# One table of stage positions for each engine, in place of one table for all five, in a two-layer model on one core

## What was changed

Each engine gets a table of its own (SP is the sync engine, which issues the transfers). Layer 1's list, the stages' contents, the matmuls and the transfers stay the same. An engine issues only the stages for which it has a function. Some waits that stood at the end of a stage move to the start of the stage that needs them, and a wait on the state scan stands ahead of the layer norm. The hunks left out give each of the other engines its own table in the same way.

```diff
--- before.py
+++ after.py
@@ -46,19 +46,24 @@
 G_LAG, Q_LAG, S_LAG, K_LAG = 1, 3, 2, 5
 
 
-PLAN = ((-12, "load"), (-6, "dd"), (1, "loadx"), (2, "tanh"), (4, "lerp"), (7, "lerp2 vr"),
-        (11, "vre kw kwe"), (13, "g"), (14, "ge"), (15, "selq.0"), (20, "selq.1"), (22, "gq"), (23, "gqe"),
-        (24, "kv.0 gk"), (25, "gke small smalle ax.0"), (26, "scan.0 axe.0"), (27, "s.0 ax.1 axe.1"),
-        (28, "se.0"), (29, "kv.1 prod.0"), (30, "scan.1 s.1"), (32, "ax.2 axe.2"), (33, "se.1"),
-        (34, "s.2 ax.3"), (35, "axe.3 se.2"), (36, "s.3 se.3"), (37, "wsum.0 prod.1"), (38, "soft.0"),
-        (40, "soft.1"), (41, "shift.0"), (43, "kv.2"), (45, "shift.1 exp"), (51, "sums.0"), (53, "wsum.1"),
-        (55, "sums.1"), (59, "norm"), (60, "ptn"), (61, "ptne pt.0 pte.0 scan.2 vw.0 vwe.0"),
-        (63, "o.0 pt.1 oe.0 pte.1 vw.1 kv.3 vwe.1"), (64, "o.1 pt.2 oe.1"), (66, "prod.2 scan.3"),
-        (67, "pte.2 vw.2"), (68, "wsum.2"), (70, "prod.3 vwe.2"), (71, "wsum.3"),
-        (72, "o.2 pt.3 oe.2 pte.3 gn1"), (73, "gnsq gn2 root.0"), (74, "root.1"), (75, "root.2"),
-        (76, "vw.3"), (78, "gn3 vwe.3"), (80, "o.3"), (85, "selT"), (86, "yT yTe"), (88, "att"),
-        (89, "base x0 oe.3"), (90, "scat join"), (92, "ln"), (94, "xT"), (96, "xTe"), (99, "gates"),
-        (101, "rank.1"), (104, "rank.2 rank.3"), (105, "rank.4 sig"))
+PLAN = {
+    "SP": ((-127, "load"), (0, "vre kwe loadx wsum.0 wsum.1 wsum.3")),
+    "ACT": ((-16, "tanh"), (1, "lerp lerp2 vre kwe ge gqe gke"), (12, "smalle"), (15, "axe.0 axe.1 axe.2"),
+        (30, "axe.3"), (45, "exp"), (60, "ptne"), (62, "pte.0"), (64, "oe.0"), (70, "pte.1 oe.1"), (71, "pte.2"),
+        (73, "oe.2"), (74, "pte.3"), (79, "oe.3"), (82, "yTe"), (95, "xTe"), (111, "gates")),
+    "POOL": ((-37, "dd"), (-13, "lerp"), (5, "lerp2"), (6, "kwe"), (21, "kv.0"), (24, "kv.1 prod.0 prod.1"),
+        (54, "norm"), (65, "kv.2"), (67, "kv.3 prod.2 prod.3 gnsq gn3 base")),
+    "PE": ((-14, "dd"), (5, "vr"), (9, "kw"), (11, "g"), (18, "gq"), (20, "gk"), (21, "small ax.0"),
+        (23, "s.0 ax.1"), (26, "s.1 ax.2"), (28, "s.2"), (29, "ax.3"), (32, "s.3"), (50, "wsum.0"),
+        (62, "ptn pt.0"), (64, "vw.0 wsum.1"), (66, "o.0 pt.1"), (71, "vw.1 wsum.2"),
+        (72, "o.1 pt.2 vw.2 wsum.3"), (73, "o.2 pt.3"), (74, "vw.3"), (76, "o.3"), (80, "yT"), (90, "att scat"),
+        (94, "xT"), (105, "gates")),
+    "DVE": ((-1, "lerp"), (13, "ge selq.0"), (16, "selq.1"), (19, "gqe"), (22, "smalle"), (25, "se.0"),
+        (26, "scan.0"), (28, "se.1"), (29, "scan.1 se.2"), (32, "se.3"), (39, "soft.0"), (41, "soft.1"),
+        (42, "shift.0"), (45, "shift.1"), (49, "sums.0"), (56, "sums.1"), (65, "vwe.0"), (66, "scan.2"),
+        (71, "scan.3 vwe.1 vwe.2 gn1"), (73, "gn2"), (74, "root.0 root.1 vwe.3"), (75, "root.2"), (88, "selT"),
+        (90, "x0 join"), (92, "ln"), (107, "gates"), (113, "rank.1"), (115, "rank.2 rank.3 rank.4 sig")),
+}
 
 
 A_KNOTS = ((0.0, 2.5), (0.438, 56.0), (0.458, 60.0), (1.0, 106.0))
...
@@ -194,28 +199,28 @@
     return out
 
 
-def body_stages():
+def body_stages(eng):
 
 
     l1 = [s for _, s in l1_slots()]
     at = []
-    for n, names in PLAN:
+    for n, names in PLAN[eng]:
         for name in names.split():
             kind, *k = name.split(".")
             at.append((n, (kind,) + tuple(int(v) for v in k)))
-    assert sorted(s for _, s in at) == sorted(s for _, s in l0_slots())
-    out = [(i * len(l1) + n, 1, ("l1", i) + s) for i in range(B) for n, s in enumerate(l1)]
-    out += [(i * len(l1) + n, 0, ("l0", i + 1) + s) for i in range(B - 1) for n, s in at]
-    out = [u for _, _, u in sorted(out, key=lambda u: u[0:2])]
+    out = [(i * len(l1) + n, 1, 0, ("l1", i) + s) for i in range(B) for n, s in enumerate(l1)]
+    out += [(i * len(l1) + n, 0, i, ("l0", i + 1) + s) for i in range(B - 1) for n, s in at]
+    out = [u for *_, u in sorted(out, key=lambda u: u[0:3])]
 
     place = {u: n for n, u in enumerate(out)}
+    order = {"PE": ((("l1", -1, "chunk", NCHUNK - 1), ("l0", 0, "xT")), (("l0", 0, "gates"), ("l1", 0, "emb"))),
+             "DVE": ((("l1", -1, "state"), ("l0", 0, "ln")), (("l0", 0, "sig"), ("l1", 0, "emb")),
+                     (("l1", -1, "chunk", NCHUNK - 1 + G_LAG), ("l0", 0, "gates"))),
+             "POOL": ((("l0", -1, "base"), ("l0", 0, "dd")),)}
     for b in range(1, B):
-        for old, new in ((("l1", b - 1, "state"), ("l0", b, "ln")), (("l1", b - 1, "chunk", NCHUNK - 1), ("l0", b, "xT")),
-                         (("l1", b - 1, "chunk", NCHUNK - 1 + G_LAG), ("l0", b, "gates")), (("l0", b, "sig"), ("l1", b, "emb"))):
-            assert place[old] < place[new], (old, new)
-        if b > 1:
-            for u in (("load",), ("dd",), ("loadx",), ("kv", 0)):
-                assert max(place[("l0", b - 1, "join")], place[("l0", b - 1, "sig")]) < place[("l0", b) + u]
+        for old, new in order.get(eng, ()):
+            old, new = (u[0:1] + (b + u[1],) + u[2:] for u in (old, new))
+            assert old[1] == 0 and old[0] == "l0" or place[old] < place[new], (old, new)
     return out
...
@@ -531,9 +536,9 @@
             eng.wait_ge(sem_, at(sem_) + base + 1)
             eng.tensor_scalar(y[:, 0:n].bitcast(I32), w[:, 0:n].bitcast(I32), -1.0, float(MAGIC),
                               ALU.mult, ALU.add).then_inc(sem_, 1)
-            eng.wait_ge(sem_, at(sem_) + base + 2)
 
         def newton_step(eng, y, v, w, n, sem_, base, k):
+            eng.wait_ge(sem_, at(sem_) + base + 3 * k + 2)
             eng.scalar_tensor_tensor(out=w[:, 0:n], in0=y[:, 0:n], scalar=-0.5, in1=y[:, 0:n],
                                      op0=ALU.mult, op1=ALU.mult).then_inc(sem_, 1)
             eng.wait_ge(sem_, at(sem_) + base + 3 * k + 3)
...
@@ -541,7 +546,6 @@
             eng.wait_ge(sem_, at(sem_) + base + 3 * k + 4)
             eng.scalar_tensor_tensor(out=y[:, 0:n], in0=w[:, 0:n], scalar=1.5, in1=y[:, 0:n],
                                      op0=ALU.add, op1=ALU.mult).then_inc(sem_, 1)
-            eng.wait_ge(sem_, at(sem_) + base + 3 * k + 5)
 
         def all_meet(eng):
...
@@ -564,7 +568,7 @@
                     now[0] = s[1]
                     f(*s[3:])
 
-        FIRST, BODY = first_stages(), body_stages()
+        FIRST = first_stages()
 
 
         @block.sync
...
@@ -674,7 +678,7 @@
             run({**st, ("p", "picked"): p_picked}, FIRST)
             sp.wait_ge(p_ld2, 16 * len(loads2))
             sp.wait_ge(first_end, 4)
-            run(st, BODY)
+            run(st, body_stages("SP"))
             sp.wait_ge(next_xT, 16 * B)
             sp.wait_ge(out_sent, 16 * B)
...
@@ -1356,6 +1360,7 @@
                 dve.wait_ge(p_nt, n0 + 1)
                 newton(dve, ly[:, ts], lv[:, ts], lw[:, ts], len(tiles), p_nt, n0 + 1)
                 n0 += 1 + NEWTON
+                dve.wait_ge(p_nt, n0)
                 for n in tiles:
                     xt = batch(n // NT)[:, n % NT * D:(n % NT + 1) * D]
                     dve.tensor_scalar(xt, xt, mv[:, n, 0:1], ly[:, n:n + 1], ALU.subtract, ALU.mult).then_inc(p_xn, 1)
...
@@ -1546,6 +1551,7 @@
                 newton_step(dve, ya, va, wa, n, gn, 4, k)
                 if k < 2:
                     return
+                dve.wait_ge(gn, at(gn) + 4 + NEWTON)
                 c3 = th[:, :].rearrange("p (n k) -> p n k", k=ADH)
                 dve.tensor_tensor(c3, c3, ya[:, :].unsqueeze(2).broadcast_to((P, n, ADH)), ALU.mult).then_inc(gn, 1)
...
@@ -1570,6 +1576,8 @@
             def l0_ln():
 
                 dve.wait_ge(x1_new, at(x1_new) + 1)
+                if now[0] > 0:
+                    dve.wait_ge(st_ready, at(st_ready))
                 for t in range(NT):
                     last = dve.bn_stats(stats[:, t, :], xr[:, t, :])
                 last.then_inc(ln_s, 1)
...
@@ -1581,6 +1589,7 @@
                 dve.tensor_scalar(lv[:, 0:NT], mv[:, 0:NT, 1], LN_EPS, None, ALU.add).then_inc(ln_s, 1)
                 dve.wait_ge(ln_s, at(ln_s) + 3)
                 newton(dve, ly, lv, lw, NT, ln_s, 3)
+                dve.wait_ge(ln_s, at(ln_s) + 3 + NEWTON)
                 for t in range(NT):
                     last = dve.tensor_scalar(xn2[:, t, :], xr[:, t, :], mv[:, t, 0:1], ly[:, t:t + 1],
                                              ALU.subtract, ALU.mult)
...
@@ -1630,7 +1639,6 @@
                 dve.tensor_tensor(g4[:, :, 0, :], g4[:, :, 0, :], m4[:, :, 0, :], ALU.mult).then_inc(gates_ready, 1)
                 dve.scalar_tensor_tensor(out=g4[:, :, 1, :], in0=g4[:, :, 1, :], scalar=SCALE, in1=m4[:, :, 1, :],
                                          op0=ALU.mult, op1=ALU.mult).then_inc(gates_ready, 1)
-                dve.wait_ge(gates_ready, at(gates_ready) + 2)
 
             def l1_emb():
                 dve.tensor_copy(wins[:, :].rearrange("p (t n) -> p t n", t=NT),
...
@@ -1655,7 +1663,6 @@
                 dve.wait_ge(sc_s, at(sc_s) + 2)
                 dve.wait_ge(*TB.was_read("si"))
```

(11 more changed lines are left out.)

## The program it belongs to

```python
x = L0_attn_x                                  # (8, 512, 128)
xn = _layernorm(x)
x = x + _L0_attn_ref(xn, ...) + _L0_ffn_ref(xn, ...)
#   _L0_attn_ref: tanh/sigmoid token shift ("lerp"), five projections, a decaying scan over
#                 time for 16 heads of 8, group norm, silu gate, output projection
#   _L0_ffn_ref:  4 groups each pick 128 query and 64 key tokens (top_k), attend with 8 heads,
#                 scatter the result back and average it
xn = _layernorm(x)
x = x + _L1_attn_ref(xn, ...) + _L1_ffn_ref(xn, ...)
#   _L1_attn_ref: linear embedding and a gated scan of 8 states
#   _L1_ffn_ref, per batch (b, t = 512 tokens), H=8 heads, E=5 experts, DH=64, K=3:
ss = jax.nn.sigmoid(x @ Ws).reshape(b, t, H, E)
sd = jax.nn.sigmoid(x @ Wd).reshape(b, t, H, E)
ms, md = _topk_mask(ss, K), _topk_mask(sd, K)
q = einsum('bthed,bthe->bhtd', (x @ Wq), sd * md)
k = einsum('bthed,bthe->bhtd', k5, ss * ms)
v = einsum('bthed,bthe->bhtd', v5, ss * ms)
attn = softmax(einsum('bhid,bhjd->bhij', q * scale, k))
out = einsum('bhij,bhjd->bihd', attn, v)
o5 = einsum('bthd,dm->bthm', out, Wo)
return einsum('bthem,bthe->btm', o5, md)
```

## The kernel as it stood

| | |
|---|---|
| time, median of 3 | 1723.4 us (1721.4 to 1725.57) |
| profiled execution: its time, its span | 1722.44 us, 1720.8 us |
| TensorE matmuls (PE) busy | 1547.3 us, 90% |
| VectorE (DVE) busy | 1184.0 us, 69% |
| GpSimd (POOL) busy | 821.3 us, 48% |
| ScalarE (ACT) busy | 562.7 us, 33% |
| DMA queue of most bytes | 14.2% of 16 engines' span |
| mean granted TensorE clock | 0.948 |

### Its profile

The page is one execution under the profiler, slowest core; times in us unless marked ns, Lnnn a source line. Parts: engine busy times, 40 slices in busy tenths (PEclk is TensorE's granted clock), DMA queues, the critical chain, the costliest instruction groups (busy, mean ns, idle before and its releaser), DMA issues.

```text
span 1720.8 us, 23133 instructions
## 1 busy us (share of the span) xinstructions
PE 1547.3 (90%) x8562; PEld 969.0 (56%) x8562; DVE 1184.0 (69%) x2074; ACT 562.7 (33%) x1229; POOL 821.3 (48%) x505
## 2 busy tenths in 40 slices
PE   4786799979999799988999799988999799996998
PEld 1464365655566465654666455664656555664555
DVE  6763777677767678576776778576776778666644
ACT  1221213532154312532145311542135321451154
POOL 0332466327752468326653368425663276522622
PEclk9586899999999999999999999999999999998999
DMA  8520311002100201003110021002110021000000
GB/s 287 169 52 23 80 25 56 2 7 74 50 32 1 58 23 50 32 1 80 25 56 2 15 66 49 32 1 80 25 56 1 7 74 50 25 1 7 1 1 7
DMA packets 36063, 72.30 MB, mean 42 GB/s; under 512 B 6017, under 2 KB 19538, under 8 KB 34290
## 3 DMA queue, kind: packets, MB, share of 16 engines
q1 hardware_dynamic: 35954, 70.84, 14.2%
HBM read 59.88 MB, written 10.94 MB: 41 GB/s over the span
## 4 chain that ended last, share of the span: by engine, by line
PE 77%; DVE 15%; POOL 3%; issue 2%; SPq 1%; ACT 1%; DMA 1%; DVEq 0%; ACTq 0%; POOLq 0%
PE bank L1218 22%; PE bank L1252 13%; PE bank L1274 6%; PE bank L1259 6%; PE bank L1232 4%; PE bank L1117 3%; PE bank L1090 2%; PE bank L1175 2%; PE bank L1166 2%; PE bank L1184 2%; PE bank L1124 2%; PE bank L1135 2%; POOL yg L555 1%; PE bank L1300 1%; DVE rk L1617 1%
## 5 line engine op out<-in xcount | busy, mean ns | idle before, releaser
L1218 PE MATMUL bank<-wqkv_s,x2T 128*128 128x512 f32 x960 | 464.6, 606 | 5.6 <-DVE yg L1684 5.6
L1252 PE MATMUL bank<-kz,qT 128*128 128x512 f32 x512 | 280.5, 630 | 43.1 <-ACT pr L958 41.1
L555 POOL TENSOR_TENSOR yg<-oo,wins 128x1280 f32<-128x1280 f32 x56 | 141.3, 2541 | 366.9 <-DVE oo L1732 366.9
L1706 DVE TENSOR_REDUCE nmax<-bank 128x1 f32<-128x512 f32 x256 | 174.8, 685 | 145.2 <-PE bank L1252 142.5
L1684 DVE TENSOR_TENSOR yg<-bank,sg 128x512 f32<-128x512 f32 x336 | 224.8, 684 | 69.8 <-PE bank L1232 38.9
L1218 PEld LDWEIGHTS bank<-wqkv_s,x2T 128*128 128x128 f32 x960 | 171.4, 195 | 150.6 <-issue 123.0
L852 ACT ACTIVATE pt<-bank 128x512 f32<-128x512 f32 x256 | 152.9, 597 | 240.6 <-PE bank L1259 239.3
L958 ACT ACTIVATE pr<-bank,nmax 128x512 f32<-128x512 f32 x256 | 175.2, 684 | 107.4 <-DVE nmax L1706 105.4
L1259 PEld LDWEIGHTS bank<-ident,pr 128*128 128x128 f32 x1024 | 132.5, 146 | 132.2 <-issue 126.3
L795 POOL TENSOR_TENSOR vv<-vv,yg 128x512 f32<-128x512 f32 x88 | 129.4, 1470 | 112.5 <-DVE yg L1684 106.3
L1259 PE MATMUL bank<-ident,pr 128*128 128x128 f32 x1024 | 158.9, 281 | 0.0
(11 more groups left out here) (246 smaller groups left out, 2303.1 us busy)
## 6 DMA issues: line engine op xcount, KB each, us to landing
vb<-v_scratch SPq DMA_DIRECT2D x32, 512.0 KB, 4.5
rb<-r_scratch SPq DMA_DIRECT2D x32, 512.0 KB, 6.4
rb<-pos_scratch SPq DMA_DIRECT2D x8, 1024.0 KB, 4.3
wqkv_s<-in_wqkv_dram SPq DMA_DIRECT2D x1, 3840.0 KB, 11.8
xT_scratch<-ax SPq DMA_DIRECT2D x9, 256.0 KB, 2.1
xTp<-xT_scratch SPq DMA_DIRECT2D x9, 256.0 KB, 10.1
v_scratch<-vb SPq DMA_DIRECT2D x8, 256.0 KB, 2.0
r_scratch<-rb SPq DMA_DIRECT2D x8, 256.0 KB, 2.2
```

The costliest lines, as they stand in the source:

```text
L555: eng.tensor_tensor(yg[:, :].rearrange("p (h e d) -> p h e d", h=H, e=E)[:, hs], oo[:, 0, :].rearrange("p (h d) -> p h d", h=H)[:, hs].uns ...
L1218: pe.matmul(bk[:, :], x2T[:, t * P:(t + 1) * P], wqkv_s[:, kind, e, :], start=True, stop=True)\
L1252: pe.matmul(bk[:, :], qT[:, h // 2, t * P:(t + 1) * P], kz[:, h % 2, h // 2, :], start=True, stop=True)\
L1706: dve.tensor_reduce(nmax[:, a:a + 1], YB.bank(f"s{a}")[:, :], X, ALU.max, negate=True)\
```

## A guess before measuring

The prediction took TensorE, busy 90% of the span, to bound the kernel, with its idle time and lost clock to be won. Sum: 1723.4 - 52 + 7 - 7 = 1671 us, range 1648 to 1698 us.

## Timing with the edit

Faster: a run takes 3.7% less time than it did.

The kernel after takes 1657.92 us, the median of 4 runs (1655.01 to 1663.43), against 1722.4 us for the kernel before on the same chip: a ratio of 0.9627, 95% interval 0.9595 to 0.966. That is about 64 us less; the prediction was 1671 us with a range of 1648 to 1698 us.

A forecast was written before the change was run, and what follows sets the result against it.

The forecast's parts named there:

- took 7 back: Tail of each batch: ranks and the lerp's part now stand ahead of the first gated chunk, costing 1 us a batch.
- The first term: VectorE's expert ranks, moved behind the last row maximum: 5.2 + 2.2 = 7.4 us a batch saved, 52 us over seven.
- 2.2 us a batch of regained clock: TensorE behind the exponential wait, at clock 0.50 and 0.54: half of 1.40 and 3.00 us of work saved at full clock.
- the block's own work: VectorE's ranks ahead of the row maximum: 2.37, 2.47 and 2.06 us, one block of 6.9 us, mostly falling into idle time later.
- The term for the other engines: Stages other engines reach in better order, such as GpSimd's lerp and TensorE's projections: about 1 us a batch, 7 us gained.

## Review

### Why the prediction was near the time but wrong in its parts

**The sum.** The kernel was forecast 52 us faster and became 64 us faster, 1657.92 us, inside the range. The parts do not bear it out. The forecast gave 52 us to the later place of the expert ranks on VectorE (the stages that make the top-3 masks for the next batch), took 7 back, and gave 7 to all other moved stages. Measured, each taken out of the new kernel alone, the ranks give 23 us and the stages around the lerp 41. The first term was 22 us too large and the last 34 too small; that they nearly cancel in the sum is luck.

**The main cause.** 41 of the 64 us come from the first stages of the next batch's layer 0: its lerp (the token shift) and its projections, which each engine now has at a place of its own. With the lerp stages of all engines put back into the new kernel, it took 1699.2 us, a ratio to the kernel before of 0.9865 where the new kernel has 0.9627. TensorE was idle 22.2 us longer and busy 20.9 us longer for the same matmuls, at a mean clock of 0.952 in place of 0.963.

Before, VectorE ran the lerp as its place in the common table said, behind two gated chunks:

```profile
382.33 0.29 DVE L1745 TENSOR_TENSOR x<-x,bank 128x128 f32<-128x128 f32 x1 [5.24 <-PE bank L1313]
...
385.80 0.69 DVE L1684 TENSOR_TENSOR yg<-bank,sg 128x512 f32<-128x512 f32 x1 [0.17 <-PE bank L1218]
386.41 0.68 DVE L1414 SCALAR_TENSOR_TENSOR th<-th,dif 128x512 f32<-128x512 f32 x1
```

The 5.24 us in brackets are idle time of VectorE before that addition. VectorE alone could not have used them for the lerp, since the lerp reads ScalarE's tanh, and the common table had that late too (place 2). It ended at 386.05 us:

```profile
385.42 0.63 ACT L858 ACTIVATE th<-th 128x512 f32<-128x512 f32 x1
```

In the new kernel ScalarE has done the tanh of this batch by 359.9 us and VectorE starts the lerp at 368.38 us. GpSimd waited for the lerp and TensorE for GpSimd, 22.3 us in total before and 4.6 us after. With VectorE's one entry put back in the new kernel it took 1679.7 us, 18 of the 41. With GpSimd's entries put back as well it took 1711.0 us, 49. Most of this further loss was no wait: TensorE was busy 23.8 us longer for the same matmuls, at a mean clock of 0.949 in place of 0.962.

**The ranks: mechanism right, size wrong.** The forecast said that the ranks stood ahead of the row maximum, that TensorE waited 5.2 us for it in each of seven batches, and that its clock fell to 0.50 and 0.54 behind that. Put behind the maximum, the ranks hold up neither: the wait went from 41.1 to 4.8 us, and in the stretches of the new tail the clock is 1.00. With only the ranks put back the kernel took 1682.0 us, 23 us more and not the 45 that the forecast's terms make, though the full 41.1 us of waits had returned. Two terms failed. The forecast gave back 1 us a batch, 7 us in all; but with the ranks late, TensorE waits for VectorE's last output additions, 9.2 + 8.8 us in total, and those waits are not there with the ranks early. And it took 2.2 us a batch of regained clock, 15 us in the sum; in the profiled runs the late ranks cut TensorE's busy time by 8.8 us with the lerp stages early (1531.3 to 1522.5 us). With the lerp stages at their old places the kernel with late ranks had 1543.4 us, only 3.9 less than the 1547.3 us before: in five of its seven batches the clock fell again, once in the tail and once behind the gap in front of the projections.

**A place just behind the last maximum was not enough.** In the old table with the ranks at place 105, right behind that maximum, the kernel gained 9 us (1714.7 us, ratio 0.9948, 0.9932 to 0.9965). The block now held up the additions for the third output tile, and TensorE waited 34.8 us in total for them, 5.0 at the longest. The new table has the ranks behind those additions as well.

**What made the block long was not seen.** The forecast read 2.37, 2.47 and 2.06 us of the ranks as the block's own work. The first two of these instructions take 0.3 to 0.4 us where GpSimd is idle. With GpSimd's two mask products beside them cut to 64 columns, which leaves out part of the computation, they took 0.45 and 0.54 us and the old kernel 1688.4 us, 35 us less, with no stage moved. The Trainium skill states this in "SBUF — State Buffer", section "Who interferes with whom": a VectorE instruction with two inputs in SBUF contends with a GpSimd instruction that reads SBUF, and so does one that runs in a two-port mode, as tensor_scalar can; the second to issue is blocked until the first has ended. By that rule, the traces agree: both instructions start while GpSimd's two products run, from 357.03 to 361.84 us, and the second ends 0.3 us behind them. In the new kernel a part remains: the first rank addition still takes 2.55 us, beside the mask product of the fourth tile.

**The term for the other engines.** For all stages that other engines reach in better order, the lerp among them, the forecast had 1 us a batch. This was the largest miss, 7 us for 41. The forecast had the stretch from 388 to 391 us before it, with TensorE busy 0.68 of 3 us at a clock of 1.00; that is this very gap, in which TensorE waits 2.3 us for GpSimd's lerp, and the forecast used it as a reason for a loss.

**Does it need a table for each engine?** That is not shown in general, but the one common order with both moves that was tried falls short. With both groups of stages moved inside the one table the kernel took 1702.9 us, ratio 0.9877 (0.9836 to 0.9918), a third of the gain. TensorE waited 15.0 us for GpSimd's last lerp, which stood behind GpSimd's gating products, and VectorE stood waiting for TensorE's gates ahead of the additions, which TensorE in turn waited for, 15.0 us more. GpSimd's token difference was not moved there.

**What stays open.** Why the clock falls more often with both VectorE's lerp and GpSimd's stages put back was not separated. VectorE's lerp put back alone left the tail's clock at 1.00; with all of GpSimd's stages back as well it fell to 0.50 in the tail of three of seven batches, in front of the projections in all seven, and a third time in six. GpSimd's token difference put back alone stretched TensorE's wait for the last output from 1.5 to 2.4 us, and its four runs fell into two pairs, 1650.7 and 1651.8 us at a mean clock of 0.962, and 1669.9 and 1672.0 us at 0.951 and 0.953, so that its cost cannot be told from nothing nor from 10 us. GpSimd's lerp places and ScalarE's tanh were not moved alone, nor were the remaining stages and waits of the change; that 41 and 23 us make up the whole 64 suggests that these give little.

### What to carry to other kernels

In engine queues that run in order, a stage belongs early on the engine that produces and late on the one that consumes; one common place can leave a wait on one of them, as the 15.0 us for GpSimd's last lerp did. Before calling an engine's idle time usable, look where its input is made: VectorE's lerp could move only because ScalarE's tanh moved too. Before moving a block off one wait, list everything behind its new place that the busiest engine needs, as the wait may only change its name: 41.1 us for the exponential became 34.8 us for the additions. When an instruction takes several times what its like takes elsewhere in the trace, look at what GpSimd does in those microseconds before taking the duration as its price.

### What the runs showed of the hardware

- VectorE's tensor_scalar of 128x320 took 0.31 us alone, 1.15 us beside a GpSimd difference of 1.2 us, and 2.46 us beside a mask product of 2.4 us; its tensor_tensor of 128x256 took 0.41 us alone and 2.55 us beside such a product. The reciprocal of 128x320 that follows took 2.14 us in each; it never ran beside a GpSimd product.
- TensorE's busy time did not follow its idle time. GpSimd's stages put back beside VectorE's lerp cost 23.8 us of busy time for 10.2 us of idle time (1524.9 to 1548.7 us, 150.9 to 161.1 us); the ranks put back alone cost 8.8 us of busy time for 21.2 us of idle time (1522.5 to 1531.3 us, 130.9 to 152.1 us).
- One kernel (GpSimd's difference put back) took 1650.7 and 1651.8 us in two runs at a mean clock of 0.962 and 1669.9 and 1672.0 us in two at 0.951 and 0.953.
